# Normalised tiles of three FFN chunks written on ScalarE, and a new order of work on every engine

**Profiler page.** How to read it: one execution, slowest core, us unless ns; L and a number is a source line. 1 busy time by engine, 2 the same in 40 slices (tenths; PEclk the granted TensorE clock), 3 DMA queues, 4 the chain that set the end, 5 groups by cost and what they waited for, 6 DMA issues and landing times.

```text
span 260.3 us, 6528 instructions
## 1 busy us (share of the span) xinstructions
PE 216.1 (83%) x2455; PEld 117.8 (45%) x2455; DVE 163.5 (63%) x523; ACT 194.1 (75%) x282; POOL 90.4 (35%) x196
## 2 busy tenths in 40 slices
PE   5965875999877977798897989999987789759890
PEld 3953242443233323344554334324455565647780
DVE  1786397156209813789959882511378989988845
ACT  4226888399999999898879999998787564575441
POOL 8810376302151115865900186100265130701200
PEclk9998599599999999999999999999999999999997
DMA  6507016100000170100161010000001100020011
GB/s 167 155 15 191 0 42 147 37 3 0 0 3 0 35 169 0 29 16 3 42 142 25 0 39 3 1 3 0 3 13 30 43 4 4 25 57 3 0 45 40
DMA packets 12352, 9.95 MB, mean 38 GB/s; under 512 B 3648, under 2 KB 9280, under 8 KB 12320
## 3 DMA queue, kind: packets, MB, share of 16 engines
q1 hardware_dynamic: 11728, 9.18, 14.6%
q10 hardware_dynamic: 592, 0.34, 0.5%
HBM read 2.09 MB, written 1.05 MB: 12 GB/s over the span
## 4 chain that ended last, share of the span: by engine, by line
PE 55%; ACT 15%; DVE 13%; issue 10%; POOL 3%; DMA 2%; SPq 1%; ACTq 1%; DVEq 0%
PE ps L1059 19%; ACT probs L663 13%; PE ps L1027 8%; PE ps L1155 5%; PE ps L1147 5%; PE ps L1066 4%; PE ps L1138 3%; PE ps L1123 3%; PE ps L1019 3%; PE ps L1055 2%; POOL probs L534 2%; DMA q_stack<-turned_q 1%; DMA w_raw_g<-in_L_attn_g_wq 1%; DVE acc_t L751 1%; PE ps L1011 1%
## 5 line engine op out<-in xcount | busy, mean ns | idle before, releaser
L663 ACT ACTIVATE probs<-ps 128x1024 f32<-128x1024 f32 x160 | 153.0, 1030 | 26.1 <-PE ps L1027 16.2
L534 POOL TENSOR_SCALAR_AFFINE_SELECT probs<-probs 128x256 f32<-128x256 f32 (+1 forms) x112 | 50.5, 469 | 81.3 <-ACT probs L663 80.3
L1059 PE MATMUL ps<-probs,v_even 128*32 128x512 f32 (+3 forms) x384 | 41.0, 515 | 9.5 <-POOL probs L534 5.4
L1027 PE MATMUL ps<-q_stack,k_stack_g 32*128 32x512 f32 (+3 forms) x384 | 37.9, 427 | 7.6 <-ACT probs L663 5.6
L1059 PE MATMUL ps<-probs,v_odd 128*32 128x512 f32 (+3 forms) x384 | 40.7, 512 | 2.1 <-POOL probs L534 1.6
L1027 PEld LDWEIGHTS ps<-q_stack,k_stack_g 32*128 32x128 f32 x384 | 17.3, 192 | 48.5 <-ACT probs L663 41.5
L808 DVE COPY v_raw<-ps 128x64 f32<-128x64 f32 x16 | 3.5, 221 | 27.7 <-PE ps L1123 27.7
L1059 PEld LDWEIGHTS ps<-probs,v_even 128*32 128x32 f32 x384 | 9.3, 111 | 21.7 <-ACT probs L663 13.7
L1059 PEld LDWEIGHTS ps<-probs,v_odd 128*32 128x32 f32 x384 | 10.2, 111 | 15.8 <-issue 9.9
L1155 PEld LDWEIGHTS ps<-w2q,h_t 128*128 128x128 f32 x128 | 15.3, 191 | 3.8 <-issue 2.9
L1155 PE MATMUL ps<-w2q,h_t 128*128 128x128 f32 x128 | 16.7, 280 | 0.2 <-ACT h_t L619 0.2
(11 more groups left out here) (129 smaller groups left out, 341.9 us busy)
## 6 DMA issues: line engine op xcount, KB each, us to landing
q_stack<-turned_q SPq DMA_DIRECT2D x30, 128.0 KB, 2.4
x<-in_L_attn_hidden SPq DMA_DIRECT2D x4, 256.0 KB, 4.1
k_stack_g<-turned_k SPq DMA_DIRECT2D x8, 128.0 KB, 2.4
v_shift<-v_turn SPq DMA_DIRECT2D x3, 192.0 KB, 2.4
out<-x SPq DMA_DIRECT2D x2, 256.0 KB, 2.5
out<-x SPq DMA_DIRECT2D x4, 128.0 KB, 1.8
w1n<-in_L_ffn_W SPq DMA_DIRECT2D x1, 256.0 KB, 2.8
w2n<-in_L_ffn_W SPq DMA_DIRECT2D x1, 256.0 KB, 3.0
```

Of the source, the lines that this page charges most:

```text
L534: ins = nc.gpsimd.affine_select(out=blk, in_=blk, compare_op=ALU.is_ge, fill=0.0, base=0, pattern=[[0, len(run)], [1, P]], channel_multipl ...
L663: nc.scalar.activation(probs[step % RING][:, :, :], ps[:, bank:bank + 2, :], ACT.Exp, scale=SCALE)\
L1027: ins = nc.tensor.matmul(ps[:, banks[g], at:at + width], k[rows[g], kt * P:(kt + 1) * P], q[rows[g], 2 * unit.part + h, q0:q0 + width], st ...
L1059: ins = nc.tensor.matmul(ps[rows, unit.bank, q0:q0 + width], (v_even, v_odd)[h][b][:, kt, g, :], p[:, g % 2, at:at + width], start=first a ...
```

**Old kernel.**

- median of 3 runs: 261.25 us (260.65 to 263.0)
- the profiled execution: 262.02 us, span 260.3 us
- TensorE matmul busy: 216.1 us (83%)
- ScalarE busy: 194.1 us (75%), of it 153.0 us in the exponentials of L663
- VectorE busy: 163.5 us (63%)
- GpSimd busy: 90.4 us (35%)
- chain that ended last: PE 55%, ACT 15%, DVE 13%, issue 10%, POOL 3%, DMA 2%

**Computes.**

```python
def _L0_attn_ref(hidden, ...):
    x = hidden
    x = x + global_latent_attn(rmsnorm(x, norm1_w), ...)   # 16 heads of 8, 4 KV heads, causal softmax, RoPE, QK norm
    x = x + local_gqa_attn(rmsnorm(x, norm2_w), ...)       # the same, causal within a window of 32 keys
    return x

def _L0_ffn_ref(x, W1, b1, W2, b2):
    Wq1 = _quantize(W1)        # clip(round(W / (mean|W| + 1e-5)), -1, 1)
    Wq2 = _quantize(W2)
    h = jax.nn.relu(jnp.einsum('bsd,fd->bsf', x, Wq1) + b1)      # 512 hidden
    return jnp.einsum('bsf,df->bsd', h, Wq2) + b2

x = _layernorm(x + _L0_attn_ref(x, ...), axis=-1)
x = _layernorm(x + _L0_ffn_ref(x, ...), axis=-1)
```

**Change tried.** The normalised tiles of F1, F2 and F3 are written on ScalarE, in both norms: a token C1 or C2 in ScalarE's list takes the tiles of that chain over, and B1 or B2 on VectorE then only makes the inverse root and a shift (-mean * inverse). F0 stays on VectorE in both norms. The squares (M) of L2, L3a and L3b go from VectorE to ScalarE. Evictions of the FFN's hidden tiles (H0E to H3E) are dealt out anew between the two. On GpSimd the local constants (LC) and the clearing of the second sequence's value tiles move from the front to a place behind the masks of the first chunk. The ternary weights (GM, TW, T1, T2) are made later. The warm-up transposes at the front are 8 and 2 where they were 4. All the lists are laid out anew around this, and the last step that uses the third pair of score banks is that of fill 73 where it was 75.

```diff
 ORDER = {
     "pe": """
-        I.4 WD X.G0 WU P0.G0 P1.G0 X.G1 D.23 K.G0 Q0.G0 Q1.G0 P0.G1 P1.G1 D.4 s s a s a s a s K.G1 a s Q0.G1 s a Q1.G1 a s GM
-        a s a s T1 a s T2 a s X.G2 a s a W.L0 s a s P0.G2 a s a s P1.G2 a s a s X.L0 a s a s a s a s P0.L0 a s P1.L0 a s s a a
+        I.8 WD X.G0 WU I.2 P0.G0 P1.G0 X.G1 D.23 K.G0 Q0.G0 Q1.G0 P0.G1 P1.G1 D.4 s s a s a s a s a s K.G1 a s Q0.G1 a s Q1.G1
+        a s a s X.G2 a s P0.G2 a s P1.G2 a s a GM s a s a s W.L0 a s X.L0 a s a s a s a s a s a s K.G2 s a P0.L0 s a s P1.L0 a
...
     "act": """
...
-        XE.L3b SQ0.L3a H0E.F1 H1E.F1 SQ0.L3b H2E.F1 GN.L3a KE.L3a GN.L3b QX.L3a G1.F2a QY.L3a e e G2.F1 QX.L3b QY.L3b XE.F2a e
-        e G1.F2b H0E.F2a XE.F2b H1E.F2a H2E.F2a H0E.F2b H3E.F2a G1.F3a H1E.F2b G1.F3b H2E.F2b XE.F3a H3E.F2b XE.F3b G2.F2a
-        H0E.F3a H0E.F3b H1E.F3a H1E.F3b G2.F2b H2E.F3b H3E.F3a H3E.F3b G2.F3a G2.F3b
+        e e e e e e e SQ0.L1 e e e e SQ1.L1 e e GN.L1 e e e e G1.F0 e e e e e e e e M.L2 e e e e XE.F0 e e XE.L2 e e e e e e e
+        e e e SQ1.L2 e e SQ0.L2 e e GN.L2 e e e e e e e e e e KE.L2 e e QX.L2 QY.L2 e e G2.F0 M.L3a e e XE.L3a M.L3b e e
+        XE.L3b SQ0.L3a G1.F1 SQ0.L3b C1.F1 GN.L3a XE.F1 H0E.F1 KE.L3a H1E.F1 QX.L3a GN.L3b QY.L3a G1.F2a H3E.F1 e e C1.F2a
+        QX.L3b G1.F2b e e C1.F2b G2.F1 XE.F2a XE.F2b H0E.F2a H0E.F2b C2.F1 H2E.F2a H2E.F2b H3E.F2a G1.F3a H3E.F2b G1.F3b
+        C1.F3a C1.F3b XE.F3a XE.F3b G2.F2a H0E.F3a H0E.F3b H1E.F3a G2.F2b C2.F2a H2E.F3a H2E.F3b C2.F2b G2.F3a G2.F3b C2.F3a
+        C2.F3b
         """,
     "dve": """
...
-        R0.L3b N1.L3a T.F2a H3E.F1 N2.L3a WE.F2a N3.L3a N1.L3b A1.F2a N2.L3b B1.F2a N3.L3b A2.F1 T.F2b KE.L3b B2.F1 u WE.F2b
-        T.F3a A1.F2b B1.F2b u WE.F3a T.F3b A1.F3a WE.F3b A1.F3b B1.F3a B1.F3b A2.F2a B2.F2a A2.F2b H2E.F3a B2.F2b A2.F3a
-        A2.F3b B2.F3a B2.F3b
+        T.F2b N2.L3a WE.F2a WE.F2b N3.L3a A1.F2a N1.L3b H2E.F1 N2.L3b B1.F2a N3.L3b KE.L3b A1.F2b QY.L3b u B1.F2b A2.F1 u
+        B2.F1 T.F3a H1E.F2a H1E.F2b WE.F3a T.F3b A1.F3a WE.F3b A1.F3b B1.F3a B1.F3b A2.F2a A2.F2b B2.F2a H1E.F3b B2.F2b
+        H3E.F3a H3E.F3b A2.F3a A2.F3b B2.F3a B2.F3b
         """,
     "pool": """
-        LC VS.G0 m m m m m m m m VS.G1 m m m m m m m m m m m m XA.L0 m m m m m m m m m m VS.G2 m m m m m m m m m VS.L0 m m m m
+        VS.G0 m m m m m m m m m m VS.G1 m m m m m m m m m m XA.L0 LC m m m m m m VS.G2 m m m m m m m m m m m m m VS.L0 m m m m
...
-LAST_WIDE = 75
+LAST_WIDE = 73
...
         @block.scalar
...
+                elif kind in ("C1", "C2"):
+                    rank, n = SPREAD[f"A{kind[1]}.{chain}"], int(kind[1]) - 1
+                    act.wait_ge(rooted, ROOTED.index(f"B{kind[1]}.{chain}") + 1)
+                    if kind == "C1":
+                        free_normalised(act, chain)
+                    for t in range(n_tiles(chain)):
+                        to = ffn_tiles(xs, chain)[:, t, :] if kind == "C1" else x1[:, first_tile(chain) + t, :]
+                        ins = nc.scalar.activation(to, ffn_tiles(z, chain)[:, t, :], ACT.Identity,
+                                                   bias=shift[(rank - 1) % 2][:, t:t + 1], scale=inverse[(rank - 1) % 2][:, t:t + 1])
+                    ins.then_inc((xs_ready, result)[n]["act"], 1)
...
         @block.vector
...
                 elif kind in ("B1", "B2"):
                     rank = SPREAD[f"A{kind[1]}.{chain}"]
                     y, ins = root(rank, GUESSES[f"G{kind[1]}.{chain}"], n_tiles(chain))
                     link(ins)
                     mean = moments[(rank - 1) % 2]
...
+                    if NORMALISED[int(kind[1]) - 1][chain][0] == "act":
+                        nc.vector.scalar_tensor_tensor(out=shift[(rank - 1) % 2][:, 0:n_tiles(chain)], in0=mean[:, 0:n_tiles(chain), 0],
+                                                       scalar=-1.0, in1=y, op0=ALU.mult, op1=ALU.mult).then_inc(rooted, 1)
+                        continue
```

More of the change, by code:

```diff
@@ L37 @@
     "pe": """
-        I.4 WD X.G0 WU P0.G0 P1.G0 X.G1 D.23 K.G0 Q0.G0 Q1.G0 P0.G1 P1.G1 D.4 s s a s a s a s K.G1 a s Q0.G1 s a Q1.G1 a s GM
-        a s a s T1 a s T2 a s X.G2 a s a W.L0 s a s P0.G2 a s a s P1.G2 a s a s X.L0 a s a s a s a s P0.L0 a s P1.L0 a s s a a
[L40 to L45, removed]
+        I.8 WD X.G0 WU I.2 P0.G0 P1.G0 X.G1 D.23 K.G0 Q0.G0 Q1.G0 P0.G1 P1.G1 D.4 s s a s a s a s a s K.G1 a s Q0.G1 a s Q1.G1
+        a s a s X.G2 a s P0.G2 a s P1.G2 a s a GM s a s a s W.L0 a s X.L0 a s a s a s a s a s a s K.G2 s a P0.L0 s a s P1.L0 a
+        s a a s a Q0.G2 s a s Q1.G2 a s T1 a s T2 a s a s a s a s X.G3 a s K.L0 s P0.G3 a s P1.G3 a s a Q0.L0 s a a s W.L1 a s
+        X.L1 a s a s K.G3 s a Q0.G3 s Q1.G3 a s a P0.L1 s a s P1.L1 a s s a a s W.F0 a s a a s W.L2 a s K.L1 a s a s Q0.L1 s a
+        a s X.F0 a s a s X.L2 a s a P0.L2 s a s P1.L2 a s a s H0.F0 a s H1.F0 a s H2.F0 a s a H3.F0 s Y0.F0 s Y1.F0 a s a
+        Y2.F0 s a a K.L2 s a Q0.L2 Y3.F0 s a W.L3a s a X.L3a W.L3b s a W.F1 P0.L3a a X.L3b P0.L3b X.F1 W.F2a W.F2b H0.F1 K.L3a
+        H1.F1 Q0.L3a H2.F1 H3.F1 s Y0.F1 K.L3b Y1.F1 Q0.L3b a Y2.F1 s Y3.F1 a X.F2a X.F2b H0.F2a H0.F2b H1.F2a H1.F2b W.F3a
+        H2.F2a H2.F2b H3.F2a W.F3b H3.F2b Y0.F2a Y0.F2b Y1.F2a X.F3a Y1.F2b X.F3b H0.F3a H0.F3b H1.F3a H1.F3b H2.F3a H2.F3b
         H3.F3a H3.F3b Y0.F3a Y0.F3b Y1.F3a Y1.F3b
@@ L48 @@
     "act": """
-        XE.G0 M.G0 XE.G1 SQ0.G0 SQ1.G0 GN.G0 KE.G0 Q0E.G0 QA.G0 WS SQ0.G1 e e e e SQ1.G1 e e GN.G1 e e e e e Q0E.G1 e e e e e
-        e e e e e e e e XE.G2 e e e e e e e e e e e e e e e e SQ1.G2 e e e e XE.L0 e e SQ0.G2 e e GN.G2 e e e e SQ1.L0 e e e e
+        XE.G0 M.G0 XE.G1 SQ0.G0 SQ1.G0 GN.G0 KE.G0 Q0E.G0 QA.G0 WS SQ0.G1 e e e e SQ1.G1 e e e e GN.G1 e e e e e Q0E.G1 e e e
+        e e e e XE.G2 e e e e SQ0.G2 e e e e e e e e SQ1.G2 e e e e e e e e GN.G2 e e e e XE.L0 e e e e e e e e e e SQ1.L0 e e
@@ L51 @@
         e e e e e e e e e e SQ0.L0 e e e e GN.L0 e e XE.G3 e e e e SQ0.G3 e e e e e e SQ1.G3 e e GN.G3 e e e e XE.L1 e e e e e
-        e e e e e SQ0.L1 e e e e e e e e SQ1.L1 e e GN.L1 e e G1.F0 e e e e e e e e e e XE.F0 e e XE.L2 e e e e e e SQ0.L2 e e
-        e e H2E.F0 e e e e e e e e e e e e e e G2.F0 SQ1.L2 e e e e GN.L2 e e KE.L2 QX.L2 QY.L2 e e G1.F1 XE.L3a e e XE.F1
-        XE.L3b SQ0.L3a H0E.F1 H1E.F1 SQ0.L3b H2E.F1 GN.L3a KE.L3a GN.L3b QX.L3a G1.F2a QY.L3a e e G2.F1 QX.L3b QY.L3b XE.F2a e
@@ L57 @@
+        QX.L3b G1.F2b e e C1.F2b G2.F1 XE.F2a XE.F2b H0E.F2a H0E.F2b C2.F1 H2E.F2a H2E.F2b H3E.F2a G1.F3a H3E.F2b G1.F3b
+        C1.F3a C1.F3b XE.F3a XE.F3b G2.F2a H0E.F3a H0E.F3b H1E.F3a G2.F2b C2.F2a H2E.F3a H2E.F3b C2.F2b G2.F3a G2.F3b C2.F3a
+        C2.F3b
         """,
     "dve": """
-        WDE WQ.0 WUE R0.G0 R1.G0 N1.G0 N2.G0 N3.G0 N4.G0 M.G1 Q1E.G0 R0.G1 R1.G1 WQ.1 HR N1.G1 N2.G1 N3.G1 KE.G1 N4.G1 M.G2 u
-        Q1E.G1 TW T1E T2E u T.L0 WE.L0 M.L0 R0.G2 R1.G2 R0.L0 N1.G2 R1.L0 u N2.G2 N3.G2 N4.G2 KE.G2 M.G3 Q0E.G2 Q1E.G2 N1.L0
@@ L61 @@
-        N2.L0 N3.L0 KE.L0 R0.G3 u R1.G3 T.L1 QX.L0 QY.L0 N1.G3 WE.L1 u N2.G3 M.L1 N3.G3 KE.G3 N4.G3 Q0E.G3 Q1E.G3 R0.L1 u
-        R1.L1 u T.L2 u WE.L2 T.F0 M.L2 WE.F0 N1.L1 A1.F0 N2.L1 N3.L1 B1.F0 KE.L1 QX.L1 QY.L1 R0.L2 u H0E.F0 H1E.F0 H3E.F0
-        A2.F0 R1.L2 B2.F0 N1.L2 u N2.L2 u N3.L2 u T.L3a T.F1 WE.L3a T.L3b M.L3a WE.F1 A1.F1 WE.L3b M.L3b B1.F1 u R0.L3a u
-        R0.L3b N1.L3a T.F2a H3E.F1 N2.L3a WE.F2a N3.L3a N1.L3b A1.F2a N2.L3b B1.F2a N3.L3b A2.F1 T.F2b KE.L3b B2.F1 u WE.F2b
-        T.F3a A1.F2b B1.F2b u WE.F3a T.F3b A1.F3a WE.F3b A1.F3b B1.F3a B1.F3b A2.F2a B2.F2a A2.F2b H2E.F3a B2.F2b A2.F3a
@@ L66 @@
-        A2.F3b B2.F3a B2.F3b
+        WDE WQ.0 WUE R0.G0 R1.G0 N1.G0 N2.G0 N3.G0 N4.G0 M.G1 Q1E.G0 R0.G1 R1.G1 WQ.1 HR N1.G1 N2.G1 N3.G1 KE.G1 u N4.G1 M.G2
+        Q1E.G1 R0.G2 u R1.G2 T.L0 TW WE.L0 M.L0 N1.G2 N2.G2 N3.G2 N4.G2 M.G3 KE.G2 R0.L0 u R1.L0 Q0E.G2 Q1E.G2 T1E T2E N1.L0
+        N2.L0 N3.L0 KE.L0 R0.G3 u R1.G3 T.L1 QX.L0 QY.L0 N1.G3 WE.L1 u N2.G3 M.L1 N3.G3 KE.G3 N4.G3 Q0E.G3 Q1E.G3 u R0.L1 u
+        R1.L1 u T.L2 T.F0 N1.L1 WE.F0 A1.F0 N2.L1 WE.L2 N3.L1 B1.F0 KE.L1 QX.L1 QY.L1 u R0.L2 R1.L2 H0E.F0 H1E.F0 N1.L2 H2E.F0
@@ L67 @@
+        N2.L2 H3E.F0 N3.L2 u A2.F0 T.L3a u WE.L3a B2.F0 T.L3b u WE.L3b T.F1 u WE.F1 R0.L3a u A1.F1 R0.L3b B1.F1 N1.L3a T.F2a
+        T.F2b N2.L3a WE.F2a WE.F2b N3.L3a A1.F2a N1.L3b H2E.F1 N2.L3b B1.F2a N3.L3b KE.L3b A1.F2b QY.L3b u B1.F2b A2.F1 u
+        B2.F1 T.F3a H1E.F2a H1E.F2b WE.F3a T.F3b A1.F3a WE.F3b A1.F3b B1.F3a B1.F3b A2.F2a A2.F2b B2.F2a H1E.F3b B2.F2b
+        H3E.F3a H3E.F3b A2.F3a A2.F3b B2.F3a B2.F3b
         """,
     "pool": """
-        LC VS.G0 m m m m m m m m VS.G1 m m m m m m m m m m m m XA.L0 m m m m m m m m m m VS.G2 m m m m m m m m m VS.L0 m m m m
@@ L70 @@
-        m m m m m m m m m XA.L1 m m m VS.G3 m m m m m XA.L2 VS.L1 XB.F0 m m m m m m m m m m m m m m m m m m m m VS.L2 XA.L3a
+        VS.G0 m m m m m m m m m m VS.G1 m m m m m m m m m m XA.L0 LC m m m m m m VS.G2 m m m m m m m m m m m m m VS.L0 m m m m
```

(52 more changed lines are left out.)

**Estimate beforehand.** ScalarE's exponentials were taken to bound the middle, with VectorE fullest behind about 195 us. End -2.5, middle +1.3 and front -1.5 made about -2.7 us: 258.5 us, between 254 and 262.5.

**Effect.** Change in run time: +2.7%.

The changed kernel took 270.07 us (median of 4 runs, 266.63 to 271.7) against 262.03 us of the kernel before on the same chip: a ratio of 1.0267, 95% interval 1.0148 to 1.0387. Every ratio in this document compares only executions in the chip's quicker state (here three of the changed kernel's four), while a median counts all, so the ratio gives a loss of some 7 us where the medians give 8. The interval lies wholly above 1, so the kernel is slower; whether by more than 2% is not settled. The profiled execution took 266.63 us (span 264.9 us) and is the quickest of the four, so it shows less of the loss than the median has.

The account below looks back on a forecast made before the run.

Parts of the forecast that it names:

- the front: Start of the kernel: later ternary weights and constants behind the first masks let the second chunk's work come earlier, perhaps 1.5 us.
- the strongest way to the other side: Before the second chunk's masks: constants delay value products, with squares exponentials lose 4 us, 263.5 us; slower by over 1%: 0.14.
- The relief of VectorE: Behind about 195 us: tiles and L3's squares leave VectorE, 9.1 - 4.7 = 4.4 us net, 2.5 us counted as gain.
- five more hidden evictions: At the end: some five more evictions given to VectorE, about 0.48 us each, 2.4 us set against its relief.
- ScalarE's price: At the end: ScalarE pays about as much more as VectorE's 4.4 us, with over 6 us of each 15 idle.
- The squares: L2's squares on a full ScalarE in the middle cost up to 2 us; L3's relieve VectorE by about 2 us.
- The very last norm: At the very end: gains next to nothing; 0.60 us of tiles go to ScalarE, a shift and two crossings come in.

Follow-up runs that it names:

- two other pairs: Changed kernel with tiles on VectorE, constants late 1.0272, first 1.0128; changed kernel with F1's first norm ahead of the rotations, constants late 1.0290, first 1.0086.
- another kernel with squares on ScalarE: The changed kernel with the constants at the front again and all normalised tiles back on VectorE: 265.84 us, ratio 1.0128 to the kernel before.

**Why the prediction was wrong.**

The forecast was 258.5 us, faster by about 1%, in a range of 254 to 262.5; the kernel took 270.07 us, slower by 2.7%.

- **Main cause: the constants on GpSimd.** They were moved from the idle front, where nothing waits for them, to a place ahead of the second chunk's masks. There they run from 60.84 to 70.0 us. TensorE waits 5.24 us for the masks behind them, ScalarE 5.38 us for TensorE, and TensorE comes back at the lower clock (eight value products in 1.94 us instead of 1.07). With the constants alone put back at the front the changed kernel took 266.17 us, a ratio to the kernel before of 1.0126 instead of 1.0267. In two other pairs that differ in the constants alone the ratio falls from 1.0272 to 1.0128 and from 1.0290 to 1.0086. So they cost 1.4 to 2.0 points, some 4 to 5 us, about half of the loss or somewhat more.
- **The step that failed.** The sum counted the front as a gain of 1.5 us and left the stall out of it. The prediction did name the stall as the strongest way to the other side, but with 4 us for stall and squares together, and with the end still giving back 2.5 us, so it came to 263.5 us (it gave the constants some 11 us; they took 9.2). The runs show that putting the constants late gave nothing at the front: by 60 us the changed lists had done 31 or 32 exponentials with the constants late and 30 to 33 with them first, against 28 in the kernel before. That gain belongs to the rest of the new order. By 80 us it was 44 to 46 with the constants late and 48 to 51 with them first, against 48. So the changed lists with the constants first were up to 3 ahead there, near the 1.5 us that were forecast, but by 200 us they stood at 150 to 152 and the kernel before at 152: a lead at the front did not last to the end. The same constants at the same place in the lists of the kernel before cost nothing (262.35 us, ratio 0.9986), as they ended at 68.5 us, just when the first mask fell due; in the changed kernel they ended at 70.0 us and TensorE had been waiting since 65.7 us. They had to be set against the time at which the next mask falls due in the new lists, not against GpSimd's low busy share of before.
- **The relief of VectorE was real and worth nothing.** The prediction took 4.4 us from VectorE; its busy time fell from 163.5 to 159.1 us, which is 4.4. The equal number is partly luck: the measured one is of the whole kernel and holds L2's squares too (some 2 us), which the prediction had not taken off, and it had counted five more hidden evictions at the end where the lists have four. Of its 4.4 us it counted 2.5 us as gain. With all tiles put back on VectorE the changed kernel took 269.77 us, a ratio of 1.0272 against 1.0267, and with the constants at the front 1.0128 against 1.0126. The intervals of the second pair would hide an effect below some 2 us, not a clear gain of 2.5. So the step from "the fullest engine gets freer" to "the end comes sooner" failed as well. A tile takes 480 ns on ScalarE against 350 on VectorE, in a run one follows the other after 0.41 us against 0.28 (four in 1.65 and in 1.12 us), and each norm also needs a shift of 0.16 us and a crossing.
- **ScalarE's price was too low.** The prediction gave ScalarE about as much more work as VectorE lost, 4.4 us. Its busy time rose by 8.3 us (194.1 to 202.4): 10.0 us of tiles and some 2.7 us for the squares of L2 and L3 with the reading of their sums, less 3.5 us of evictions that left it; the remaining 0.9 us is overlap. No run shows that this extra work cost time as such: with the tiles gone again from ScalarE the time stayed. The Trainium skill, in "ScalarE: Activation LUTs", section "What ACT_TABLE_LOAD costs", gives an ACTIVATE with immediate scale and bias 186 ns and 0.833 ns per element, and some 93 ns more for each operand that is a pointer. An estimate from these figures for a tile of 128 elements with both from pointers is 186 + 186 + 107 = 479 ns. The trace agrees, with 481 to 484 ns.
- **The squares.** The prediction priced the squares of L2 among the full exponentials at up to 2 us, and counted those of L3 as pure relief. With the constants at the front, putting all eight back on VectorE took the ratio from 1.0126 to 1.0051 (263.74 us), 2.0 us, and against 265.84 us of another kernel with squares on ScalarE, on the same chip, it is 2.1 us. The intervals overlap, so a cost of about 2 us for all eight is likely rather than settled. L2's four keep ScalarE for only 1.3 us (159.46 to 160.77), so the agreement with the forecast is in part luck. Where the cost arises the traces do not show: ScalarE waits 1.39 us for a residual tile ahead of a square of L3 with exponentials behind it, but without the squares it waits 2.40 us for scores at that place.
- **The very last norm.** "Next to nothing" was about right: from the last product to the last tile it took 5.15 us (257.41 to 262.56) instead of 4.79 (252.99 to 257.78).
- **What stays open.** With constants and squares both put back, a ratio of 1.0051 (1.0013 to 1.0090) is left, some 1.3 us. One candidate is seen and not priced. In the changed kernel VectorE rotates L3a and L3b inside F1's first norm, TensorE waits 6.34 us for F1's tiles, and its clock from 215 to 230 us is 0.77 where it was 1.00. Moving that norm ahead of the rotations cut this wait to 2.44 us but opened one of 3.85 us at the next output projection, whose operand VectorE turns only behind the rotations, and the time stayed within its intervals. The new order on TensorE puts this projection ahead of F1's hidden products, which stood ahead of it before. No run changed that place.

**What to carry to other kernels.**

Work that nothing waits for, moved off an idle front, has to be priced at its new place by when the next instruction behind it in the same queue falls due after the change; the earlier the rest runs, the less room there is. Here GpSimd stood idle for 12.00 us at the residual sum just ahead of the constants; a place ahead of that sum might have hidden their 9.2 us, which no run tried. An engine with a low busy share still stops everything if a long block stands ahead of short work on the critical chain. Taking work from the fullest engine pays only if a wait on the chain ends sooner for it: look for that wait before counting the relief. And a wait that gets shorter has gone only if no other opens behind it: add up all waits of the stretch.

**What the hardware showed that I had not expected.**

- A wait of TensorE costs twice. Behind its 5.24 us of waiting the granted clock was 0.64 from 70 to 80 us, and products ran at the 1.2 GHz level; the same came from 215 to 230 us, where the clock was 0.77 and four transposes took 1.09 us instead of 0.66.
- On ScalarE a square with a sum is two instructions: 324 ns for the square and 212 ns to read the sum. They overlap, and four tiles in a run took 1.3 us. On VectorE the square takes some 500 ns and reading the sum 0.08 us.
- Tiles handed to ScalarE cost nothing that could be measured in lists laid out for them (1.0272 without, 1.0267 with), and with them alone in the old lists, at places that I chose, the kernel took 3.5% more.
